# Two feed-forward stages with low-rank experts on one Trainium2 core: the narrow product in three float32r matmuls

## The chip, the core and the metric

The kernel runs on one core of a Trainium2 chip. The metric is the device time of one execution in microseconds (us); lower is better. The engines named here are TensorE (PE in the profile; PEld are its weight loads), VectorE (DVE), ScalarE (ACT), GpSimd (POOL) and the queue of SyncE (SP), which issues the transfers.

## The reference

Two mixture layers with low-rank experts stand one behind the other, on 1024 tokens of width 512, and their result is added to the input. Cut to what matters:

```python
# first layer, with a language bias on the logits
logits = x @ Wr.T + 5.0 * one_hot(language)
gates  = softmax over the top two logits, zero elsewhere
y      = x @ W.T + 2.0 * sum_e gates[e] * ((x @ A[e].T) @ B[e].T)
# second layer, on y
p        = softmax(y @ W_gate.T)
adapted  = p - sigmoid(y @ W_thr.T + b_thr) / 8
weights  = max(adapted, 0) / their sum
out      = x + y @ W_base.T + b_base + 2.0 * sum_e weights[e] * ((y @ A2[e].T) @ B2[e].T)
```

There are 8 experts of rank 16, so each layer has 128 low-rank columns.

## The kernel before

The products of weights are folded ahead of the tokens. With M2 the second layer's low-rank, gate, threshold and base columns side by side (138 + 512 columns), the kernel forms F = W M2 (and adds an identity for the skip path) and G = B M2. Then `xn` = x F is the narrow part for each token tile (274 columns: 128 + 8 of the first layer, 138 of the second), `hg` is the first layer's low-rank activation times its gates, and y2 = x F2 + hg G on the 138 narrow columns is what the second layer's gates are worked out from. The output of a tile is x F + hg G + hw B2 on the 512 base columns.

There are T = 8 tiles of 128 tokens, in two groups of 4. Nearly every product is made in three matmuls: each operand is kept as a `_hi` part (a cast to float32r, on ScalarE) and a `_lo` part (the whole minus hi, on VectorE, helper `minus` at L501), and the helper `three` gives hi*hi, hi*lo and lo*hi, which `product` (L311) accumulates. The one exception is y2 (L412): it multiplies plain fp32 operands, `hgT` (the transposed hg) and `G_narrow` (138 columns), in one matmul for each tile.

The order of the work is written out by hand for each engine, with semaphores between them. For a group g: VectorE forms hg in `layer1_gates(g)` (a chain of small operations that ends in L574, which releases `hg_set`); PE transposes it (L382) into bank 2 or 3; ScalarE copies the bank twice (`hgT_copy`: plain into `hgT`, releasing `hg_sc`, and cast into `hgT_hi`, releasing `hg_hi`); PE forms y2 (`y2_group`, after `gn_sc` and `hg_sc`); VectorE subtracts for `hgT_lo` (`hgT_low`, releases `hg_lo`), adds y2 (`y2_sum`), and works out the second layer's gates (`layer2_shift`, `layer2_gates`), whose end L627 gives hw. On PE the base products `out_x(t)` (12 matmuls of 512 columns each) stand between these steps:

```python
transpose_hg(0); out_x(0); y2_group(0); out_x(1)
transpose_hg(1); out_x(2); y2_group(1); out_x(3)
transpose_hw(0); out_x(4); out_lora(0); out_lora(1); transpose_hw(1)
```

The last tile's output is made in two halves of 256 columns. G's narrow columns (`G_narrow`, plain) and its base columns (`G_hi`, `G_lo`) lie in tiles of their own; the lora products of `out_lora` read `G_hi`, `G_lo`, `hgT_hi` and `hgT_lo`.

Of the kernel before, what the change touches and what calls it, by code (L numbers as in the profile page):

```python
# [29 lines left out]
F32R = mybir.dt.float32r  # L30
# [3 lines left out]
P = 128  # L34
# [8 lines left out]
def adaln_ffn_kernel(nc, xT, itok, W, M1T, M2T, B1, B2T, b_base, b_thr, out):  # L43
    CHUNKS, _, K, CT = xT.shape
    _, Q, D = W.shape
    O = out.shape[1]
# [4 lines left out]
    N2 = M2T.shape[2] - O  # L51
    T = CHUNKS * CT // P
    TC = CT // P
    GROUP = 4
    PAIR = 2
    NX = N1 + N2
    NF = NX + O
    CUT = (N2 + O) // 4 * 2
    PART = [(0, CUT), (CUT, N2 + O)]
# [5 lines left out]
    with ctx:  # L65
        def sb(name, shape, dt=F32):
            return ctx.enter_context(nc.sbuf_tensor(name, shape, dt))

        def sem(name):
# [24 lines left out]
        F_lo = sb("F_lo", [P, K, NF], F32R)  # L94
        B1_hi = sb("B1_hi", [P, Q, ER], F32R)
        B1_lo = sb("B1_lo", [P, Q, ER], F32R)
        G_narrow = sb("G_narrow", [P, N2])
        G_hi = sb("G_hi", [P, O], F32R)
        G_lo = sb("G_lo", [P, O], F32R)
        B2T_hi = sb("B2T_hi", [P, O], F32R)  # L100
        B2T_lo = sb("B2T_lo", [P, O], F32R)
        hgT = sb("hgT", [P, T * P])
        hgT_hi = sb("hgT_hi", [P, T * P], F32R)
        hgT_lo = sb("hgT_lo", [P, T * P], F32R)
        hwT_hi = sb("hwT_hi", [P, T * P], F32R)
# [25 lines left out]
        bank = [ctx.enter_context(nc.psum_tensor(f"bank{i}", [P, 512], F32)) for i in range(8)]  # L131
        F_BANK = [[0, 1, 2, 3], [4, 5, 6, 7]]
        XN_BANK = [0, 1]
        G_BANK = [2, 3]
        TR_BANK = [2, 3]
        Y2_BANK = [0, 1]
# [13 lines left out]
        f_mm, xn_mm, g_mm, y2_mm, out_mm, hg_T, hw_T = map(sem, (  # L150
            "f_mm", "xn_mm", "g_mm", "y2_mm", "out_mm", "hg_T", "hw_T"))

        m2_hi, m1_hi, x_hi, f_hi, xn_sc, gn_sc, g_hi, hg_sc, hg_hi, hw_hi, exp1, exp2 = map(sem, (
            "m2_hi", "m1_hi", "x_hi", "f_hi", "xn_sc", "gn_sc", "g_hi", "hg_sc", "hg_hi", "hw_hi", "exp1", "exp2"))

        zeros_set, w_hi, w_lo, m2_lo, m1_lo, x_lo, f_lo, g_lo, hg_lo, hw_lo = map(sem, (
            "zeros_set", "w_hi", "w_lo", "m2_lo", "m1_lo", "x_lo", "f_lo", "g_lo", "hg_lo", "hw_lo"))
# [6 lines left out]
        def tok(t):  # L164
            return slice(t * P, (t + 1) * P)

        def group_tok(g):
            return slice(g * GROUP * P, (g + 1) * GROUP * P)
# [60 lines left out]
        @block.scalar  # L229
        def _(act):  # L230
            nc.scalar.preload_act_table(ACT.Exp)

            def copy(dst, src):

                return nc.scalar.copy(dst, src)  # L235

            for q in range(Q):
                for i, (a, b) in enumerate(PART):
                    act.wait_ge(ld_m2[q][i], 16)
                    copy(M2T_hi[:, q, a:b], M2T_sb[:, q, a:b]).then_inc(m2_hi, 1)  # L240
            for c in range(CHUNKS):
                act.wait_ge(ld_x[c], 16)
                copy(xT_hi[:, :, chunk_tok(c)], xT_sb[:, :, chunk_tok(c)]).then_inc(x_hi, 1)
                if c == 0:
                    act.wait_ge(ld_m1, 16)
                    copy(F_hi[:, :, 0:N1], M1T_sb[:, :, :]).then_inc(m1_hi, 1)

            def f_part(i, k):

                a, b = PART[i]  # L250
                act.wait_ge(f_mm, i * K + k + 1)
                copy(F_hi[:, k, N1 + a:N1 + b], bank[F_BANK[i][k]][:, 0:b - a]).then_inc(f_hi, 1)

            for k in range(K):
                f_part(0, k)

            def xn_copy(t):

                act.wait_ge(xn_mm, t + 1)
                copy(xn[:, t, :], bank[XN_BANK[t % 2]][:, 0:NX]).then_inc(xn_sc, 1)  # L260

            def hgT_copy(g):

                act.wait_ge(hg_T, g + 1)
                copy(hgT[:, group_tok(g)], bank[TR_BANK[g]][:, :]).then_inc(hg_sc, 1)
                copy(hgT_hi[:, group_tok(g)], bank[TR_BANK[g]][:, :]).then_inc(hg_hi, 1)

            def exp_gap(g):

                act.wait_ge(gap_set, g + 1)  # L270
                nc.scalar.activation(egap[:, g * GROUP:(g + 1) * GROUP], gap[:, g * GROUP:(g + 1) * GROUP],
                                     ACT.Exp).then_inc(exp1, 1)

            def exp_shifted(g):

                act.wait_ge(shift_set, 2 * (g + 1))
                nc.scalar.activation(ex[:, g * GROUP:(g + 1) * GROUP, :], shifted[:, g * GROUP:(g + 1) * GROUP, :],
                                     ACT.Exp).then_inc(exp2, 1)

            def hwT_copy(g):  # L280

                act.wait_ge(hw_T, g + 1)
                copy(hwT_hi[:, group_tok(g)], bank[TR_BANK[g]][:, :]).then_inc(hw_hi, 1)

            for t in range(GROUP):
                f_part(1, t)
                xn_copy(t)
            exp_gap(0)

            act.wait_ge(g_mm, 1)  # L290
            copy(G_narrow[:, :], bank[G_BANK[0]][:, 0:N2]).then_inc(gn_sc, 1)
            copy(G_hi[:, 0:CUT - N2], bank[G_BANK[0]][:, N2:CUT]).then_inc(g_hi, 1)
            act.wait_ge(g_mm, 2)
            copy(G_hi[:, CUT - N2:O], bank[G_BANK[1]][:, 0:N2 + O - CUT]).then_inc(g_hi, 1)
            for t in range(GROUP, T):
                xn_copy(t)
            hgT_copy(0)
            exp_gap(1)
            hgT_copy(1)
            exp_shifted(0)  # L300
            hwT_copy(0)
            exp_shifted(1)
            hwT_copy(1)
# [3 lines left out]
        def _(pe):  # L307
# [6 lines left out]
            def three(a_hi, a_lo, b_hi, b_lo):  # L314
                return [(a_hi, b_hi), (a_hi, b_lo), (a_lo, b_hi)]
# [84 lines left out]

            def y2_group(g):

                pe.wait_ge(gn_sc, 1)
                pe.wait_ge(hg_sc, g + 1)
                for j in range(g * GROUP // PAIR, (g + 1) * GROUP // PAIR):

                    if j < 2:
                        pe.wait_ge(xn_sc, T - 1 + j)
                    else:
                        pe.wait_ge(y2_set, j - 1)  # L410
                    for i in range(PAIR):
                        last = nc.tensor.matmul(bank[Y2_BANK[j % 2]][:, i * N2:(i + 1) * N2],  # L412
                                                hgT[:, tok(PAIR * j + i)], G_narrow[:, :], start=True, stop=True)
                    last.then_inc(y2_mm, 1)

            def out_x(t):
# [21 lines left out]
            def lora(dst, t, cols):  # L438

                product(dst,  # L440
                        three(hgT_hi[:, tok(t)], hgT_lo[:, tok(t)], G_hi[:, cols], G_lo[:, cols])
                        + three(hwT_hi[:, tok(t)], hwT_lo[:, tok(t)], B2T_hi[:, cols], B2T_lo[:, cols]),
                        first=False).then_inc(out_mm, 1)

# [45 lines left out]
        def _(dve):  # L490
            steps = [0]

            def link(ins):

                steps[0] += 1
                ins.then_inc(step_done, 1)
                dve.wait_ge(step_done, steps[0])

            def minus(lo, whole, hi):

                return nc.vector.tensor_tensor(lo, whole, hi.bitcast(F32), ALU.subtract)  # L501

            def over_experts(v):
                return v.unsqueeze(2).broadcast_to([P, v.shape[1], E])
# [37 lines left out]
            dve.wait_ge(iota_set, 1)  # L542
            link(nc.vector.tensor_tensor(spoken[:, :, :], over_experts(itok_sb[:, :]), expert[:, :, :], ALU.is_equal))

            def layer1_gates(g):

                s = slice(g * GROUP, (g + 1) * GROUP)
# [5 lines left out]
                if g == 0:  # L553
                    dve.wait_ge(rank_set, 1)
                link(nc.vector.tensor_tensor(ranked1[:, s, :], tied1[:, s, :], rank[:, s, :], ALU.mult))
                link(nc.vector.tensor_reduce(pick1[:, s], ranked1[:, s, :], AX.X, ALU.max))
                link(nc.vector.tensor_tensor(first[:, s, :], rank[:, s, :], over_experts(pick1[:, s]), ALU.is_equal))
                link(nc.vector.scalar_tensor_tensor(rest[:, s, :], first[:, s, :], MASKED, logit[:, s, :],
                                                    ALU.mult, ALU.add))
                link(nc.vector.tensor_reduce(top2[:, s], rest[:, s, :], AX.X, ALU.max))  # L560
# [13 lines left out]
                nc.vector.tensor_tensor(hg[:, s, :].rearrange("p t (e r) -> p t e r", e=E),  # L574
                                        xn[:, s, 0:ER].rearrange("p t (e r) -> p t e r", e=E),
                                        over_rank(g1[:, s, :]), ALU.mult).then_inc(hg_set, 1)

            def hgT_low(g):
                dve.wait_ge(hg_hi, g + 1)
                minus(hgT_lo[:, group_tok(g)], bank[TR_BANK[g]][:, :], hgT_hi[:, group_tok(g)]).then_inc(hg_lo, 1)  # L580

            def hwT_low(g):
                dve.wait_ge(hw_hi, g + 1)
# [51 lines left out]
                                        ALU.add).then_inc(out_set, 1)  # L635

            layer1_gates(0)
            dve.wait_ge(g_hi, 1)
            minus(G_lo[:, 0:CUT - N2], bank[G_BANK[0]][:, N2:CUT], G_hi[:, 0:CUT - N2]).then_inc(g_lo, 1)
            dve.wait_ge(g_hi, 2)  # L640
            minus(G_lo[:, CUT - N2:O], bank[G_BANK[1]][:, 0:N2 + O - CUT], G_hi[:, CUT - N2:O]).then_inc(g_lo, 1)
            layer1_gates(1)
            hgT_low(0)
            y2_sum(0)
            layer2_shift(0)
            layer2_gates(0)
            hgT_low(1)
            y2_sum(1)
            layer2_shift(1)
            hwT_low(0)  # L650
# [61 lines left out]
```

## Time and profile before

| | |
|---|---|
| runs | 79.03, 78.89, 78.33 us; median 78.89 us |
| span of the profiled execution | 77.8 us |
| PE busy, PE weight loads busy | 73.6 us (95%), 67.5 us (87%) |
| VectorE, ScalarE, GpSimd busy | 42.1 us, 20.3 us, 6.1 us |
| instructions | 1191 |

The span runs from the first to the last instruction of the profiled execution. The timed runs hold some time around it: the median is 1.1 us above the span. A matmul's record in the trace is longer than its share of PE's time, since matmuls are pipelined; what one costs is read from the distance of two starts, or from the chain of work that ended last, where pieces lie end to end. A plain fp32 matmul leaves two records with a weight load each, so the 8 matmuls of y2 stand there as 16 records.

### The profile page before, as it was taken

The numbers are of one execution on the slowest core, as the hardware profiler recorded it, in microseconds if no ns is written. First come the engines' busy times: TensorE is split into PE (matmuls) and PEld (weight loads), VectorE is DVE, ScalarE is ACT, GpSimd is POOL, SyncE is SP. The second block draws the span as 40 slices with busy tenths as digits, with TensorE's granted clock in tenths as the row PEclk, the third lists the DMA queues.
The fourth block names the chain that finished last, engine by engine and source line by source line (L and its number), as shares of the span: only waits on it lengthen the run. The fifth ranks groups of instructions, "written<-read, shape, count | busy, mean of one in ns | idle before, by whom it ended". The sixth has DMA issues, their size and how long they took to land.

```text
span 77.8 us, 1191 instructions
## 1 busy us (share of the span) xinstructions
PE 73.6 (95%) x447; PEld 67.5 (87%) x447; DVE 42.1 (54%) x120; ACT 20.3 (26%) x43; POOL 6.1 (8%) x13
## 2 busy tenths in 40 slices
PE   4979999999999999999999999999999999999960
PEld 4959999999999999999989888888888888998850
DVE  0069497681399848860188938946836030303470
ACT  6216144677533540423340050003003000000000
POOL 5100000000796000000000000000000000000000
PEclk9999999999999999999999999999999999999999
DMA  0799999998000000000000000000003303030365
GB/s 11 189 319 320 286 341 387 350 354 280 25 0 0 0 0 0 8 4 0 0 0 0 0 0 0 0 0 0 8 0 135 135 0 135 0 135 0 135 233 172
DMA packets 6004, 7.70 MB, mean 99 GB/s; under 512 B 752, under 2 KB 4080, under 8 KB 6000
## 3 DMA queue, kind: packets, MB, share of 16 engines
q1 hardware_dynamic: 6000, 7.65, 29.5%
q8 instruction: 3, 0.05, 0.3%
q14 instruction: 1, 0.01, 0.0%
HBM read 5.55 MB, written 2.10 MB: 98 GB/s over the span
## 4 chain that ended last, share of the span: by engine, by line
PE 90%; DMA 4%; DVE 1%; SPq 1%; issue 0%
PE bank L311 63%; PE bank L326 22%; DMA W_sb<-in_W_dram 4%; PE bank L412 2%; PE bank L382 2%; DVE W_hi L512 1%; DVE xT_sb L660 1%; SPq L180 1%; PE bank L333 0%
## 5 line engine op out<-in xcount | busy, mean ns | idle before, releaser
L311 PE MATMUL bank<-F_hi,xT_hi 128*128 128x274 f32 (+2 forms) x68 | 23.1, 339 | 0.0
L311 PE MATMUL bank<-F_hi,xT_lo 128*128 128x274 f32 (+2 forms) x68 | 22.6, 332 | 0.0
L311 PE MATMUL bank<-F_lo,xT_hi 128*128 128x274 f32 (+2 forms) x68 | 22.6, 332 | 0.0
L311 PEld LDWEIGHTS bank<-F_hi,xT_lo 128*128 128x128 f32 x68 | 12.8, 189 | 1.2
L311 PEld LDWEIGHTS bank<-F_lo,xT_hi 128*128 128x128 f32 x68 | 12.9, 189 | 1.0
L311 PEld LDWEIGHTS bank<-F_hi,xT_hi 128*128 128x128 f32 x68 | 12.8, 189 | 1.0
L634 DVE TENSOR_TENSOR xT_sb<-bank,b_sb 128x512 f32<-128x512 f32 x7 | 4.8, 690 | 10.9 <-PE bank L311 10.9
L326 PE MATMUL bank<-M2T_lo,W_hi 128*128 128x324 f32 (+1 forms) x32 | 10.6, 340 | 0.0
L326 PE MATMUL bank<-M2T_hi,W_lo 128*128 128x324 f32 (+1 forms) x32 | 10.4, 334 | 0.0
L326 PE MATMUL bank<-M2T_hi,W_hi 128*128 128x324 f32 (+1 forms) x32 | 6.6, 358 | 0.6 <-DVE W_hi L512 0.6
L326 PEld LDWEIGHTS bank<-M2T_lo,W_hi 128*128 128x128 f32 x32 | 6.8, 214 | 0.0
L326 PEld LDWEIGHTS bank<-M2T_hi,W_lo 128*128 128x128 f32 x32 | 6.7, 211 | 0.0
L501 DVE TENSOR_TENSOR xT_lo<-xT_sb,xT_hi 128x1024 fp32r<-128x1024 f32 x4 | 5.9, 1498 | 1.5 <-ACT xT_hi L235 1.5
L326 PEld LDWEIGHTS bank<-M2T_hi,W_hi 128*128 128x128 f32 x32 | 5.9, 224 | 0.8 <-DVE W_hi L512 0.8
L501 DVE TENSOR_TENSOR F_lo<-bank,F_hi 128x324 fp32r<-128x324 f32 (+1 forms) x8 | 3.5, 487 | 3.7 <-ACT F_hi L235 3.7
L235 ACT COPY xn<-bank 128x274 f32<-128x274 f32 x8 | 3.1, 389 | 8.8 <-PE bank L311 8.8
L235 ACT CAST M2T_hi<-M2T_sb 128x324 fp32r<-128x324 f32 (+1 forms) x8 | 3.5, 465 | 6.6 <-DMA M2T_sb<-in_M2T_dram 6.6
L235 ACT CAST xT_hi<-xT_sb 128x1024 fp32r<-128x1024 f32 x4 | 4.2, 1048 | 2.5 <-DMA xT_sb<-in_xT_dram 2.5
L321 PE MATMUL bank<-zeros 128*128 128x128 bf16 x32 | 3.6, 313 | 1.0 <-DVE zeros L509 1.0
L512 DVE CAST W_hi<-W_sb 128x512 fp32r<-128x512 f32 x4 | 1.7, 426 | 4.8 <-DMA W_sb<-in_W_dram 4.7
L321 PEld LDWEIGHTS bank<-zeros 128*128 128x128 bf16 x32 | 3.3, 148 | 1.0 <-DVE zeros L509 1.0
L235 ACT CAST hwT_hi<-bank 128x512 fp32r<-128x512 f32 x2 | 1.2, 586 | 11.0 <-PE bank L382 11.0
(93 smaller groups left out, 95.6 us busy)
## 6 DMA issues: line engine op xcount, KB each, us to landing
xT_sb<-in_xT_dram SPq DMA_DIRECT2D x4, 512.0 KB, 8.1
out_dram<-xT_sb SPq DMA_DIRECT2D x7, 256.0 KB, 2.0
W_sb<-in_W_dram SPq DMA_DIRECT2D x4, 256.0 KB, 4.8
M2T_sb<-in_M2T_dram SPq DMA_DIRECT2D x4, 163.0 KB, 4.7
M2T_sb<-in_M2T_dram SPq DMA_DIRECT2D x4, 162.0 KB, 3.9
M1T_sb<-in_M1T_dram SPq DMA_DIRECT2D x1, 272.0 KB, 6.8
B_sb<-in_B_dram SPq DMA_DIRECT2D x1, 256.0 KB, 9.4
B2T_sb<-in_B2T_dram SPq DMA_DIRECT2D x1, 256.0 KB, 7.1
```

The costliest lines, as they stand in the source:

```text
L180: sp.dma_start(M2T_sb[:, q, a:b], M2T[:, q, a:b]).then_inc(ld_m2[q][i], 16)
L235: return nc.scalar.copy(dst, src)
L311: mm = nc.tensor.matmul(dst, lhsT, rhs, start=first and n == 0, stop=last and n == len(terms) - 1)
L321: nc.tensor.matmul(bank[0][:, 0:P], zeros[:, :], zeros[:, :], start=True, stop=True)
L326: return nc.tensor.matmul(bank[F_BANK[i][k]][:, 0:b - a], W_part[:, q, k * P:(k + 1) * P], M2T_part[:, q, a:b], start=first, stop=last)
L382: last = nc.tensor.transpose(bank[TR_BANK[g]][:, i * P:(i + 1) * P], h[:, g * GROUP + i, :], ident[:, :])
L412: last = nc.tensor.matmul(bank[Y2_BANK[j % 2]][:, i * N2:(i + 1) * N2], hgT[:, tok(PAIR * j + i)], G_narrow[:, :], start=True, stop=True)
L501: return nc.vector.tensor_tensor(lo, whole, hi.bitcast(F32), ALU.subtract)
L512: nc.vector.tensor_copy(W_hi[:, q, :], W_sb[:, q, :]).then_inc(w_hi, 1)
L634: nc.vector.tensor_tensor(out_sb[:, t, :], bank[OUT_BANK[t % RING]][:, :], b_sb[:, :], ALU.add).then_inc(out_set, 1)
L660: nc.vector.tensor_tensor(out_sb[:, T - 1, half], bank[HALF_BANK[h]][:, 0:HALF], b_sb[:, half], ALU.add).then_inc(out_set, 1)
```

## The change

`G_narrow`, `hgT` and the semaphores `gn_sc` and `hg_sc` are gone. G is kept whole in `G_hi` and `G_lo` (6 unused columns, 138 narrow, 512 base), and each tile's y2 is `three` matmuls of 138 columns over `hgT_hi`, `hgT_lo` and the narrow columns of `G_hi`, `G_lo`. `y2_group` waits for `g_lo` and `hg_lo`, both released by VectorE, in place of `gn_sc` and `hg_sc`, both released by ScalarE.

```diff
     NX = N1 + N2
+    GAP = -N2 % 16
...
-        G_narrow = sb("G_narrow", [P, N2])
-        G_hi = sb("G_hi", [P, O], F32R)
-        G_lo = sb("G_lo", [P, O], F32R)
+        G_hi = sb("G_hi", [P, GAP + N2 + O], F32R)
+        G_lo = sb("G_lo", [P, GAP + N2 + O], F32R)
...
-        hgT = sb("hgT", [P, T * P])
...
                 act.wait_ge(hg_T, g + 1)
-                copy(hgT[:, group_tok(g)], bank[TR_BANK[g]][:, :]).then_inc(hg_sc, 1)
                 copy(hgT_hi[:, group_tok(g)], bank[TR_BANK[g]][:, :]).then_inc(hg_hi, 1)
...
             act.wait_ge(g_mm, 1)
-            copy(G_narrow[:, :], bank[G_BANK[0]][:, 0:N2]).then_inc(gn_sc, 1)
-            copy(G_hi[:, 0:CUT - N2], bank[G_BANK[0]][:, N2:CUT]).then_inc(g_hi, 1)
+            copy(G_hi[:, GAP:GAP + CUT], bank[G_BANK[0]][:, 0:CUT]).then_inc(g_hi, 1)
             act.wait_ge(g_mm, 2)
-            copy(G_hi[:, CUT - N2:O], bank[G_BANK[1]][:, 0:N2 + O - CUT]).then_inc(g_hi, 1)
+            copy(G_hi[:, GAP + CUT:GAP + N2 + O], bank[G_BANK[1]][:, 0:N2 + O - CUT]).then_inc(g_hi, 1)
...
-                pe.wait_ge(gn_sc, 1)
-                pe.wait_ge(hg_sc, g + 1)
+                pe.wait_ge(g_lo, 1)
+                pe.wait_ge(hg_lo, g + 1)
...
                     for i in range(PAIR):
-                        last = nc.tensor.matmul(bank[Y2_BANK[j % 2]][:, i * N2:(i + 1) * N2],
-                                                hgT[:, tok(PAIR * j + i)], G_narrow[:, :], start=True, stop=True)
+                        own = tok(PAIR * j + i)
+                        last = product(bank[Y2_BANK[j % 2]][:, i * N2:(i + 1) * N2],
+                                       three(hgT_hi[:, own], hgT_lo[:, own], G_hi[:, GAP:GAP + N2], G_lo[:, GAP:GAP + N2]))
...
                 link(nc.vector.tensor_tensor(first[:, s, :], rank[:, s, :], over_experts(pick1[:, s]), ALU.is_equal))
+                if g == 1:
+                    hgT_low(0)
...
-            dve.wait_ge(g_hi, 1)
-            minus(G_lo[:, 0:CUT - N2], bank[G_BANK[0]][:, N2:CUT], G_hi[:, 0:CUT - N2]).then_inc(g_lo, 1)
-            dve.wait_ge(g_hi, 2)
-            minus(G_lo[:, CUT - N2:O], bank[G_BANK[1]][:, 0:N2 + O - CUT], G_hi[:, CUT - N2:O]).then_inc(g_lo, 1)
+            for i, (a, b) in enumerate(PART):
+                dve.wait_ge(g_hi, i + 1)
+                minus(G_lo[:, GAP + a:GAP + b], bank[G_BANK[i]][:, 0:b - a], G_hi[:, GAP + a:GAP + b]).then_inc(g_lo, 1)
             layer1_gates(1)
-            hgT_low(0)
             y2_sum(0)
             layer2_shift(0)
+            hgT_low(1)
             layer2_gates(0)
-            hgT_low(1)
             y2_sum(1)
```

The lora products read the same columns as before, now behind the offset GAP + N2 = 144.

On PE, between `out_x(0)` and `out_x(1)`, the four plain matmuls of the first group's y2 stood before:

```order
L311 MATMUL bank<-F_lo,xT_hi 128x512
L311 MATMUL bank<-F_hi,xT_lo 128x512
L412 MATMUL bank<-G_narrow,hgT 128x138 x4
L311 MATMUL bank<-F_hi,xT_hi 128x512
L311 MATMUL bank<-F_lo,xT_hi 128x512
```

With the change the same place of PE's order reads (the rows of three repeat for each of the four tiles):

```order
L308 MATMUL bank<-F_lo,xT_hi 128x512
L308 MATMUL bank<-F_hi,xT_lo 128x512
L308 MATMUL bank<-G_hi,hgT_hi 128x138
L308 MATMUL bank<-G_lo,hgT_hi 128x138
L308 MATMUL bank<-G_hi,hgT_lo 128x138
L308 MATMUL bank<-G_hi,hgT_hi 128x138
L308 MATMUL bank<-G_lo,hgT_hi 128x138
L308 MATMUL bank<-G_hi,hgT_lo 128x138
```

Four matmuls of 138 columns have become twelve; nothing else on PE has moved, and the second group's y2 changes in the same way.

On VectorE, the end of the second group's `layer1_gates` and what follows it stood so before (the first subtraction of `hgT_lo` comes behind hg):

```order
L573 TENSOR_TENSOR g<-gate 128x32
L574 TENSOR_TENSOR hg<-xn,g 128x512
L501 TENSOR_TENSOR hgT_lo<-bank,hgT_hi 128x512
L591 TENSOR_TENSOR y<-bank,xn 128x276 x2
L601 TENSOR_REDUCE top<-y 128x4
L602 TENSOR_SCALAR negated<-y,bthr_sb 128x4
L604 TENSOR_SCALAR shifted<-negated 128x4
L606 TENSOR_TENSOR shifted<-y,top 128x4x8
L613 TENSOR_SCALAR den<-ex 128x4
```

With the change, the first group's subtraction stands 14 operations earlier, inside `layer1_gates(1)`:

```order
L558 TENSOR_REDUCE pick<-ranked 128x4
L559 TENSOR_TENSOR first<-rank,pick 128x32
L499 TENSOR_TENSOR hgT_lo<-bank,hgT_hi 128x512
L562 SCALAR_TENSOR_TENSOR rest<-first,logit 128x32
L564 TENSOR_REDUCE top<-rest 128x4
```

And the second group's stands ahead of `layer2_gates(0)`, where it stood behind it:

```order
L578 TENSOR_TENSOR hg<-xn,g 128x512
L591 TENSOR_TENSOR y<-bank,xn 128x276 x2
L601 TENSOR_REDUCE top<-y 128x4
L602 TENSOR_SCALAR negated<-y,bthr_sb 128x4
L604 TENSOR_SCALAR shifted<-negated 128x4
L606 TENSOR_TENSOR shifted<-y,top 128x4x8
L499 TENSOR_TENSOR hgT_lo<-bank,hgT_hi 128x512
L613 TENSOR_SCALAR den<-ex 128x4
```

VectorE has as many operations as before; both subtractions come earlier in its order.

## Rows read from the trace of the kernel before

**Rows 1.** Page: PE's busy time, share and instructions; granted clock in 40 slices.

```profile
PE 73.6 (95%) x447; PEld 67.5 (87%) x447; DVE 42.1 (54%) x120; ACT 20.3 (26%) x43; POOL 6.1 (8%) x13
...
PEclk9999999999999999999999999999999999999999
```

**Rows 2.** Page: the chain that ended last, shares of the span by line.

```profile
PE bank L311 63%; PE bank L326 22%; DMA W_sb<-in_W_dram 4%; PE bank L412 2%; PE bank L382 2%; DVE W_hi L512 1%; DVE xT_sb L660 1%; SPq L180 1%; PE bank L333 0%
```

**Rows 3.** The chain's pieces in time order: start us, length us, what, records.

```profile
19.59 0.24 PE bank L333 x5
...
38.10 0.44 PE bank L382 x4
38.54 2.79 PE bank L311 x12
41.33 0.94 PE bank L412 x8
...
48.29 0.94 PE bank L412 x8
```

**Rows 4.** Groups by form: line, engine, shapes, count | busy us, mean ns of one.

```profile
L412 PE MATMUL bank<-G_narrow,hgT 128*128 128x138 f32 x16 | 2.2, 281 | 0.0
...
L412 PEld LDWEIGHTS bank<-G_narrow,hgT 128*128 128x128 f32 x16 | 2.2, 190 | 0.2
...
L311 PEld LDWEIGHTS bank<-G_hi,hgT_lo 128*128 128x128 f32 x9 | 1.7, 188 | 0.3
...
L382 PEld LDWEIGHTS bank<-ident,hg 128*128 128x128 f32 x8 | 1.0, 140 | 0.1
...
L333 PEld LDWEIGHTS bank<-ident_bf 128*128 128x128 bf16 x5 | 0.2, 97 | 0.1
```

**Rows 5.** PE's timeline (start us, length us), 256 columns: first and last of 24.

```profile
66.56 0.28 PE L311 MATMUL bank<-F_hi,xT_hi 128*128 128x256 f32 x1
...
69.30 0.28 PE L311 MATMUL bank<-F_hi,xT_lo 128*128 128x256 f32 x1
```

**Rows 6.** Timeline around the first group's y2, all engines.

```profile
38.56 0.19 DVE L549 SCALAR_TENSOR_TENSOR logit<-spoken,xn 128x32 f32<-128x32 f32 x1 [4.20 <-ACT xn L235]
38.58 0.59 ACT L235 COPY hgT<-bank 128x512 f32<-128x512 f32 x1
...
39.68 0.19 DVE L557 TENSOR_TENSOR first<-rank,pick 128x32 f32<-128x32 f32 x1
...
39.91 0.19 DVE L558 SCALAR_TENSOR_TENSOR rest<-first,logit 128x32 f32<-128x32 f32 x1
...
40.93 1.13 PEld L412 LDWEIGHTS bank<-G_narrow,hgT 128*128 128x128 f32 x8
...
42.62 0.69 DVE L574 TENSOR_TENSOR hg<-xn,g 128x512 f32<-128x512 f32 x1
...
43.23 0.68 DVE L501 TENSOR_TENSOR hgT_lo<-bank,hgT_hi 128x512 fp32r<-128x512 f32 x1
...
43.84 0.79 DVE L591 TENSOR_TENSOR y<-bank,xn 128x276 f32<-128x276 f32 x2
...
44.66 0.59 PEld L382 LDWEIGHTS bank<-ident,hg 128*128 128x128 f32 x4
```

**Rows 7.** Timeline around the second group's y2, all engines.

```profile
45.52 0.59 ACT L235 COPY hgT<-bank 128x512 f32<-128x512 f32 x1 [4.77 <-PE bank L382]
...
46.77 0.17 DVE L613 TENSOR_SCALAR den<-ex 128x4 f32<-128x4 f32 x1 [1.29 <-ACT ex L277]
...
47.90 1.12 PEld L412 LDWEIGHTS bank<-G_narrow,hgT 128*128 128x128 f32 x8
...
48.82 0.69 DVE L627 TENSOR_TENSOR hw<-y,g 128x512 f32<-128x512 f32 x1
...
51.62 0.59 PEld L382 LDWEIGHTS bank<-ident,hw 128*128 128x128 f32 x4
```

More of the change, by code:

```diff
@@ L151, in adaln_ffn_kernel @@
             "f_mm", "xn_mm", "g_mm", "y2_mm", "out_mm", "hg_T", "hw_T"))
-        m2_hi, m1_hi, x_hi, f_hi, xn_sc, gn_sc, g_hi, hg_sc, hg_hi, hw_hi, exp1, exp2 = map(sem, (
-            "m2_hi", "m1_hi", "x_hi", "f_hi", "xn_sc", "gn_sc", "g_hi", "hg_sc", "hg_hi", "hw_hi", "exp1", "exp2"))
+        m2_hi, m1_hi, x_hi, f_hi, xn_sc, g_hi, hg_hi, hw_hi, exp1, exp2 = map(sem, (
+            "m2_hi", "m1_hi", "x_hi", "f_hi", "xn_sc", "g_hi", "hg_hi", "hw_hi", "exp1", "exp2"))
         zeros_set, w_hi, w_lo, m2_lo, m1_lo, x_lo, f_lo, g_lo, hg_lo, hw_lo = map(sem, (
@@ L440, in lora @@
                 product(dst,
-                        three(hgT_hi[:, tok(t)], hgT_lo[:, tok(t)], G_hi[:, cols], G_lo[:, cols])
+                        three(hgT_hi[:, tok(t)], hgT_lo[:, tok(t)], G_hi[:, GAP + N2:][:, cols], G_lo[:, GAP + N2:][:, cols])
                         + three(hwT_hi[:, tok(t)], hwT_lo[:, tok(t)], B2T_hi[:, cols], B2T_lo[:, cols]),
@@ L543, in _, with hgT_low @@
             link(nc.vector.tensor_tensor(spoken[:, :, :], over_experts(itok_sb[:, :]), expert[:, :, :], ALU.is_equal))
+            def hgT_low(g):
+                dve.wait_ge(hg_hi, g + 1)
+                minus(hgT_lo[:, group_tok(g)], bank[TR_BANK[g]][:, :], hgT_hi[:, group_tok(g)]).then_inc(hg_lo, 1)
             def layer1_gates(g):
@@ L576, in layer1_gates @@
                                         over_rank(g1[:, s, :]), ALU.mult).then_inc(hg_set, 1)
-            def hgT_low(g):
-                dve.wait_ge(hg_hi, g + 1)
-                minus(hgT_lo[:, group_tok(g)], bank[TR_BANK[g]][:, :], hgT_hi[:, group_tok(g)]).then_inc(hg_lo, 1)
             def hwT_low(g):
```

## Prediction, made before the changed kernel had run

> **What bounds the kernel now.** I read the page's busy times first. PE is busy 95% of the span, VectorE 54%, ScalarE 26%, and the granted clock is full in all 40 slices [rows 1], which is the 2.4 GHz level. Then the chain that ended last: 63% of the span is L311, 22% L326, and the y2 matmuls at L412 and the transposes at L382 have 2% each [rows 2]. The chain's pieces lie end to end on PE around y2: a transpose piece ends at 38.54, `out_x(0)` ends at 41.33, the first y2 follows with 0.94 us and the second one from 48.29 with 0.94 us [rows 3]. So PE is a queue without a gap here, and every nanosecond of PE's work that is added or removed at y2 appears at the end, unless PE also comes to wait. The question is therefore the price of one float32r matmul of 138 columns, and whether VectorE is in time.
>
> **What is removed.** Two groups of four plain fp32 matmuls, 8 records and 0.94 us each [rows 3]: 1.88 us, or 0.235 us a matmul and 0.1175 us a record. Each record has a weight load of its own (16 loads beside 16 matmul records) [rows 4].
>
> **What is added on PE.** 8 tiles by 3 = 24 float32r matmuls of 138 columns, each with a load of 128x128. The trace has no float32r matmul below 256 columns, so its price p is bounded by neighbours.
> - By columns alone: 24 matmuls of 256 columns start 66.56 to 69.30, 2.74 us over 23 distances, 0.119 us each [rows 5]. The 512-column ones take 2.79/12 = 0.2325 us [rows 3]. The slope is (0.2325 - 0.119)/256 = 0.44 ns a column, and 118 columns fewer than 256 give 0.119 - 0.052 = 0.067 us. That is the lowest p.
> - By the load: a load of a float32r operand has a record of 188 ns, of the plain fp32 one 190 ns, of a bf16 one 97 ns [rows 4]. Whatever part of such a record is latency, the fp32 and float32r loads occupy the path some 91 ns longer than bf16, so 0.091 us is a floor for p if loads can't overlap each other. On the other side, plain fp32 records with a load of the same length follow each other at 0.1175 us [rows 3, 4], so the load takes no more than that. The transposes, whose load has 140 ns, take 0.44/4 = 0.110 us [rows 3, 4]. The load thus sets p between 0.091 and 0.1175.
>
> I take the load as the limit: 138 columns fill only 0.067 us and can't cover it. Inside those bounds I take 0.112, midway between their middle (0.104) and the 256-column row (0.119), since that row shows that load and columns of about that length just cover each other. The Trainium skill, "TensorE: Matmul & The Clock Gate", section "LDWEIGHTS (loading the stationary operand)", gives a load as its columns divided by 1.2 GHz, 107 ns for 128; with that as p the added work would be 2.56 us and the net +0.68. The bf16 load's 97 ns record, which holds latency as well, is already shorter than that, so the rule can only hold for the 4-byte loads.
>
> PE's sum: 24 x 0.112 = 2.69 us, less 1.88, is **+0.81 us**, half of it at each group. The bounds of the load give +0.30 (0.091) and +0.94 (0.1175). Reading the first operand's hi part for two matmuls in a row saves nothing: the 256-column products do so too, and hold a load for each matmul.
>
> **ScalarE.** It loses a copy of hgT in each group (0.59 us [rows 6, 7]) and one of `G_narrow`. Nothing is gained by that alone: PE no longer waits for these copies. Its cast of `hgT_hi` now begins where the plain copy did, at 38.58 and ends by 39.17 [rows 6].
>
> **VectorE, first group.** PE's wait moves from ScalarE's first copy to VectorE's subtraction. `first` starts at 39.68, the next operation at 39.91 [rows 6]; the cast has ended by then (39.17), so the subtraction starts at 39.91 with no wait and ends 0.68 later, at 40.59. PE pulls the first y2 load at 40.93 [rows 6]: 0.34 us to spare, cost nothing. If the cover were gone, PE would wait by what is missing, one for one. Queued behind the subtraction is the rest of `layer1_gates(1)`; it moves by the distance at which the next operation follows, 43.84 - 43.23 = 0.61 us [rows 6]. hg of the second group then ends at 42.62 + 0.69 + 0.61 = 43.92, and PE takes it at 44.66 plus 0.40 for the longer y2: 1.14 us to spare. `y2_sum(0)` starts at 43.84 as before, since the same 0.61 us has gone from in front of it. The wider subtraction for G_lo (324 columns for 186) falls before 38.56, where VectorE has been idle for 4.20 us [rows 6]: nothing.
>
> **VectorE, second group.** The transposes come 0.40 later, so the cast starts at about 45.92 in place of the plain copy's 45.52 and ends at 46.51 [rows 7]; the subtraction runs 46.55 to 47.23, PE needs it at 47.90 + 0.40 = 48.30: 1.07 us to spare. Behind it `den` starts at 47.17 instead of 46.77 [rows 7], which delays hw by 0.40: 48.82 + 0.69 + 0.40 = 49.91, where PE takes it at 51.62 + 0.81 = 52.43 [rows 7]. Nothing. The transfers are not touched; stores follow PE.
>
> **Sum.** The profiled span becomes 77.8 + 0.81 = 78.6 us, and with the 1.1 us that the runs' median has around the span, 78.89 + 0.81 = 79.7 us.
>
> **The rivals.**
> 1. *A matmul this narrow loses the float32r rate* and streams four passes like plain fp32: p = 0.235 us, the removed matmul's own price. 24 x 0.235 = 5.64, less 1.88, is +3.76: 82.65 us. For it: the trace shows float32r only at 256 columns and more, at about a quarter of plain fp32's price per column (0.119/256 against 0.235/138: 0.46 against 1.70 ns). Against it: the prices at 256 and 512 columns lie on one line, with no sign of a step. 13%.
> 2. *The load hides* (the case on the other side, not slower): loads overlap, or most of the 188 ns is latency, and the columns set the price, 0.067 us. 24 x 0.067 = 1.61, less 1.88, is -0.27: 78.6 us. It decides at p = 1.88/24 = 0.078 us; up to p = 0.091 the time is at most 79.2. For it: a bf16 stream at L333 runs at 0.24/5 = 0.048 us with records of 97 ns [rows 3, 4], so a load record is longer than what it occupies. Against it: the 91 ns that 4-byte loads have on top look like throughput. 15%. The Trainium skill, same page, section "Back-to-back issue gap", gives 81 ns for a stream of load and matmul pairs at 128 columns; with it the net would be 24 x 0.081 - 1.88 = +0.06 us. No row here shows a pair at that pace with a 4-byte load.
> 3. *PE waits for VectorE* in the first group. It decides when the subtraction ends after 40.93, that is 0.34 us later than worked out; a semaphore's way to PE takes part of that. With 0.3 us of wait on top the time is 80.0 us. Against it: every start above is from the trace, and nothing ahead of the subtraction changes. 4%.
>
> **How the numbers follow.** The load as limit has 68%: predicted 79.7 us, its own range 79.2 to 79.9 before the scatter of the medians (the runs differ by 0.7 us). The range for 8 in 10 leaves out rival 1 and a little of the scatter: 78.6 (rival 2) to 80.2. One per cent, about what a measurement of this kernel can tell from no change, is 0.79 us; my forecast lies right on it, and p decides: above 0.111 slower. Half of the 68% goes to slower with rival 1 and rival 3, 0.51; within 1% the other half and nearly all of rival 2, 0.46; faster by over 1% would need p below 0.045, less than the columns alone: 0.03.
>
> **What would show it.** In the changed profile 24 matmul and 24 load records of 138 columns; each group's y2 as a chain piece of 12 records and about 1.34 us instead of 0.94. A piece of 2.82 us is rival 1, one of 0.80 rival 2. Rival 3 would be an idle time of PE or PEld ahead of the first y2 with `hgT_lo` as releaser. The chain should still be PE nearly throughout, and no wait for `hg_set`, `hg_lo` or `hw_set` should stand on PE. The prediction is wrong if a y2 matmul costs other than 0.091 to 0.1175 us, or if the base products (0.2325 us each) change their pace after the narrow ones.

## The result and the profile after

| | before | after |
|---|---|---|
| median of 22 runs | 79.03 us | 79.97 us |
| ratio, 95% interval | | 1.0112 (1.0077 to 1.0148) |
| span of the profiled execution | 77.8 us | 77.9 us |
| PE records | 447 | 455 |
| from the first transpose to VectorE's last operation | 37.07 us | 37.88 us |

The change costs 1.1%, 0.89 us on 79.03. Each kernel has faster and slower runs, some 2% apart at the most; the ratio compares the faster ones alone, the medians are over all. The page of the changed kernel, its busy times (as in [rows 1]):

```profile
PE 72.6 (93%) x455; PEld 66.0 (85%) x455; DVE 42.3 (54%) x120; ACT 19.2 (25%) x40; POOL 6.0 (8%) x13
```

The two spans hide the loss. The chain of the changed kernel (start us, length us, what, records), to be held against [rows 3], shows where it is:

```profile
21.37 16.03 PE bank L308 x120
37.40 0.44 PE bank L379 x4
37.83 6.92 PE bank L308 x36
...
45.19 6.92 PE bank L308 x36
...
75.28 0.42 DVE xT_sb L658
```

A piece of 36 records is base product, y2 and base product in one, since all three now come from the same line. 6.92 less twice 2.79 is 1.34 us for the 12 narrow matmuls, where 0.94 stood: +0.40 a group. From 37.40 to 75.28 there are 37.88 us, where the kernel before has 37.07 from its transposes at 38.10 to VectorE's last operation, which its chain starts at 75.17:

```profile
75.17 0.42 DVE xT_sb L660
```

The difference is 0.81 us. That the transposes start 0.70 us earlier than before comes from the first stage, which differed from one profiled execution to the next (below).

The narrow matmuls one by one, PE's timeline of the changed kernel (start us, length us):

```profile
40.52 0.27 PE L308 MATMUL bank<-G_lo,hgT_hi 128*128 128x138 f32 x1
...
41.64 0.27 PE L308 MATMUL bank<-G_hi,hgT_lo 128*128 128x138 f32 x1
```

These are the second and the last of the first group's twelve: 1.12 us over ten distances, 0.112 us each. VectorE around it, from the timeline, to be held against [rows 6, 7]:

```profile
39.20 0.69 DVE L499 TENSOR_TENSOR hgT_lo<-bank,hgT_hi 128x512 fp32r<-128x512 f32 x1
...
40.23 0.19 PEld L308 LDWEIGHTS bank<-G_hi,hgT_hi 128*128 128x128 f32 x1
...
45.84 0.69 DVE L499 TENSOR_TENSOR hgT_lo<-bank,hgT_hi 128x512 fp32r<-128x512 f32 x1 [1.08 <-ACT hgT_hi L234]
46.45 0.16 DVE L613 TENSOR_SCALAR den<-ex 128x4 f32<-128x4 f32 x1
...
48.50 0.69 DVE L627 TENSOR_TENSOR hw<-y,g 128x512 f32<-128x512 f32 x1
```

The first subtraction ends at 39.89 and PE's load comes at 40.23, 0.34 us later, as worked out from the rows of before.

### The profile page after: what moved, and what is told of

The parts are those of the page before. It is cut to its first block, busy times and chain, and to the rows that moved or that the text cites. A ratio compares the mean times of both kernels' runs of the same rounds, so it can differ in the third digit from the quotient of the medians.

```text
span 77.9 us, 1205 instructions
## 1 busy us (share of the span) xinstructions
PE 72.6 (93%) x455; PEld 66.0 (85%) x455; DVE 42.3 (54%) x120; ACT 19.2 (25%) x40; POOL 6.0 (8%) x13
## 4 chain that ended last, share of the span: by engine, by line
PE 69%; DMA 13%; SPq 10%; ACT 2%; issue 1%; DVE 1%
PE bank L308 67%; DMA xT_sb<-in_xT_dram 13%; SPq L179 4%; PE bank L379 2%; SPq L181 2%; SPq L185 2%; ACT xT_hi L234 1%; SPq L182 1%; SPq L183 1%; DVE F_lo L499 1%; DVE xT_sb L658 1%; ACT F_hi L234 0%
## 5 line engine op out<-in xcount | busy, mean ns | idle before, releaser
L323 PE MATMUL bank<-M2T_lo,W_hi 128*128 128x324 f32 (+1 forms) x32 | 9.7, 314 | 0.0
L323 PE MATMUL bank<-M2T_hi,W_lo 128*128 128x324 f32 (+1 forms) x32 | 9.6, 311 | 0.0
L323 PE MATMUL bank<-M2T_hi,W_hi 128*128 128x324 f32 (+1 forms) x32 | 5.8, 318 | 0.9 <-DVE W_hi L510 0.7
L323 PEld LDWEIGHTS bank<-M2T_hi,W_hi 128*128 128x128 f32 x32 | 4.9, 189 | 1.4 <-DVE W_hi L510 0.9
L323 PEld LDWEIGHTS bank<-M2T_hi,W_lo 128*128 128x128 f32 x32 | 6.0, 189 | 0.0
L323 PEld LDWEIGHTS bank<-M2T_lo,W_hi 128*128 128x128 f32 x32 | 6.0, 188 | 0.0
L308 PE MATMUL bank<-G_lo,hgT_hi 128*128 128x138 f32 (+2 forms) x17 | 5.5, 325 | 0.0
L308 PE MATMUL bank<-G_hi,hgT_lo 128*128 128x138 f32 (+2 forms) x17 | 5.5, 324 | 0.0
L308 PE MATMUL bank<-G_hi,hgT_hi 128*128 128x138 f32 (+2 forms) x17 | 5.4, 318 | 0.0
```

The lines of the kernel that those rows point to most:

```text
L308: mm = nc.tensor.matmul(dst, lhsT, rhs, start=first and n == 0, stop=last and n == len(terms) - 1)
L323: return nc.tensor.matmul(bank[F_BANK[i][k]][:, 0:b - a], W_part[:, q, k * P:(k + 1) * P], M2T_part[:, q, a:b], start=first, stop=last)
```

## The experiments

The measure is the stretch from the first transpose's start to the start of VectorE's last operation in the chain, since it leaves the first 38 us out: 37.07 us before, 37.88 after.

| kernel | stretch, us | ratio to before (95%) |
|---|---|---|
| moved only | 37.07 | 1.0033 (0.998 to 1.0085) |
| two terms | 36.92 | 0.9998 (0.9946 to 1.005) |
| 64 columns | 37.87 | 1.0067 (1.0012 to 1.0121) |
| 200 columns | 37.87 | 1.0141 (1.0059 to 1.0223) |
| joint | 37.06 | 0.9991 (0.9944 to 1.0037) |
| interleaved | 37.88 | 1.0114 (1.0048 to 1.0181) |
| old place | 46.97 | 1.1224 (1.113 to 1.1318) |
| plain, 64 columns | 36.96 | one run, no ratio |
| bf16 | 36.82 | 0.9937 (0.9874 to 1.0) |
| bf16 split | 36.82 | 0.9936 (0.988 to 0.9993) |

**Is it the matmuls or the move?** The kernel before, with both subtractions moved and the wait added:

```diff
                 pe.wait_ge(hg_sc, g + 1)
+                pe.wait_ge(hg_lo, g + 1)
...
+                if g == 1:
+                    hgT_low(0)
...
             layer1_gates(1)
-            hgT_low(0)
             y2_sum(0)
             layer2_shift(0)
+            hgT_low(1)
             layer2_gates(0)
-            hgT_low(1)
```

> The kernel before with plain fp32 y2, but with both subtractions for hgT_lo at their new places on VectorE and PE's y2 waiting for hg_lo as well. Theory (the matmuls cost it all, moving and waiting cost nothing): y2 stays 0.94 us a group, no wait on PE, time ratio to before 1.000 (within 0.3%). Rival (the new place or the new wait carries part of the loss): PE idle ahead of y2, or a later transpose; ratio up to 1.011.

The stretch is that of before to the hundredth (75.39 - 38.32), and y2 has its 0.94 us in the chain:

```profile
38.32 0.44 PE bank L382 x4
...
41.54 0.94 PE bank L413 x8
...
75.39 0.42 DVE xT_sb L662
```

The ratio's interval reaches from 0.998 to 1.0085 and by itself excludes little; the trace shows that the move costs PE nothing.

**Is the loss paid for each matmul?** Two terms instead of three:

```diff
-   three(hgT_hi[:, own], hgT_lo[:, own], G_hi[...], G_lo[...])
+   three(hgT_hi[:, own], hgT_lo[:, own], G_hi[...], G_lo[...])[:2]
```

> The changed kernel with two of the three matmuls for each tile of y2: lo times hi is left out, so y2 is less exact. Theory (each narrow float32r matmul costs one weight load, 0.112 us): each group's chain piece falls from 1.34 to 0.89 us, 16 x 0.112 = 1.79 us in all, 0.90 us below the changed kernel and 0.09 below the one before; ratio to before 0.999. Rival (a fixed cost of the switch or of a wait, not of the matmuls): less than 0.3 us below the changed kernel, ratio above 1.007.

```profile
38.04 6.45 PE bank L308 x32
```

6.45 less twice 2.79 is 0.87 us for 8 matmuls, 0.109 each. The whole loss is gone. There is no fixed cost of the switch.

**Does the price follow the columns?** 64 columns for two of the three terms, and 200 for all:

```diff
+   matmul(left[:, 0:64], hgT_hi[:, own], G_lo[:, GAP:GAP + 64], ...)
+   matmul(left[:, 0:64], hgT_lo[:, own], G_hi[:, GAP:GAP + 64], ...)
```

```diff
+   product(bank[...][:, i * N2:i * N2 + 200], three(..., G_hi[:, GAP:GAP + 200], G_lo[:, GAP:GAP + 200]))
```

> The changed kernel with hi*hi of y2 on all 138 columns, but hi*lo and lo*hi on the first 64 columns only (the correction of the other 74 is left out). Theory (the load sets the price): nothing changes, 1.34 us a group, ratio to before 1.011. Rival (columns set the price, at 0.44 ns a column as between 256 and 512): 16 matmuls x 74 columns x 0.44 ns = 0.52 us less, 1.08 us a group, ratio 1.005. Rival (a narrow matmul makes four passes): 64 columns cost far less than 138, over 0.9 us less in all.

> The changed kernel with all 24 matmuls of y2 on 200 columns instead of 138; the 62 extra columns are not used. Theory (the load sets the price as long as it is longer than the columns, 200 of which take 0.119 - 56 x 0.00044 = 0.094 us): still 0.112 us each, 1.34 us a group, ratio to before 1.011. Rival (columns): 24 x 62 x 0.44 ns = 0.65 us more, 1.66 us a group, ratio 1.019.

At 64 columns, the second tile in the chain:

```profile
41.47 0.14 PE bank L411
41.61 0.08 PE bank L412
41.69 0.11 PE bank L413
```

A tile takes 0.14 + 0.08 + 0.11 = 0.33 us, three times 0.11. At 200 columns:

```profile
37.60 6.92 PE bank L308 x36
```

6.92 again. At 64, 138 and 200 columns a float32r matmul has one price, and both rivals are out: by columns the stretch would differ by 0.52 + 0.65 us between the two runs, and it is 37.87 us in both. The ratio 1.0067 of the first is below the 1.011 expected, but its interval (to 1.0121) holds it; the interval of the second holds the rival's 1.019 as well, so it is the trace that decides.

**Is it the number of matmuls?** Two matmuls, and so two loads, for three matmuls' worth of columns:

```diff
+   matmul(at[:, i * N2:(i + 2) * N2], hgT_hi[:, own], G_hi[:, GAP:GAP + 2 * N2], start=True, stop=False)
+   matmul(at[:, i * N2:(i + 1) * N2], hgT_lo[:, own], G_hi[:, GAP:GAP + N2], start=False, stop=True)
```

> The changed kernel with two matmuls for each tile of y2: hi times 276 columns of G_hi in one, and lo times hi on 138. It streams as many columns as the three (414) with one load fewer; hi*lo is left out, the second 138 columns are not used. Theory (price = the longer of own columns and the next load): 276 columns take 0.128 us, 138 take 0.112, 0.240 a tile, 0.96 us a group for 1.34, ratio to before about 1.001. Rival (the columns are what is paid): 414 columns as before, 1.34 us a group, ratio 1.011.

```profile
40.15 0.12 PE bank L411
...
40.34 0.17 PE bank L411
40.51 0.07 PE bank L412
...
41.07 2.82 PE bank L308 x12
```

41.07 + 2.82 - 40.15, less the base product's 2.79, is 0.95 us a group. The same 414 columns a tile in two matmuls instead of three are as cheap as plain fp32: what is paid goes with the number of matmuls, each of which has its load, and not with the columns.

**How far ahead does a load run?** The first group's narrow matmuls between wide ones:

```diff
-            y2_group(0)
-            out_x(1)
+            for n, (dst, a, b, first, stop, end) in enumerate(narrow):
+                mm = nc.tensor.matmul(dst, a, b, start=first, stop=stop)
...
+                nc.tensor.matmul(bank[OUT_BANK[1]][:, :], wide[n][0], wide[n][1], start=n == 0, stop=False)
```

> The changed kernel with the first group's 12 narrow matmuls placed alternately between the 12 wide ones of the base product behind them; same work, nothing left out. Theory A (the loads run at most one matmul ahead, so a narrow matmul still has to wait for the next load): base product, y2 and base product together stay 6.92 us, ratio to before 1.011. Theory B (loads run further ahead, so a wide neighbour of 0.2325 us can hide the narrow one's load): a narrow matmul falls to its columns' 0.067 us, 12 x 0.045 = 0.54 us less, 6.38 us, ratio 1.004. VectorE gets the first y2 some 2.4 us later, which the 2.5 us to spare ahead of the transpose of hw cover.

```profile
37.65 2.79 PE bank L308 x12
40.43 0.06 PE bank L484
...
40.77 0.07 PE bank L484
40.84 0.28 PE bank L487
...
44.56 0.44 PE bank L379 x4
```

44.56 - 37.65 = 6.91 us. The narrow one takes its own 0.07 us, but the wide one behind it takes 0.28 instead of 0.2325. That fits a load that runs at most one matmul ahead: the wide one had to wait for a load that the narrow one was too short to cover. So in these runs a matmul costs the longer of its own columns and the next matmul's load, and a wide neighbour further off doesn't help. Theory B fell.

**Was the move needed?** The changed kernel with both subtractions where they were:

```diff
-                if g == 1:
-                    hgT_low(0)
...
+            hgT_low(0)
             y2_sum(0)
             layer2_shift(0)
-            hgT_low(1)
             layer2_gates(0)
+            hgT_low(1)
```

> The changed kernel with both subtractions for hgT_lo back at their places of before on VectorE; same work. Theory: PE's first y2 load is due at 40.93 on the clock of the trace before and the subtraction ends at 43.9, so PE waits about 3.0 us; the second group's subtraction stands behind the gates of the second layer and ends some 1.4 us after PE wants it. About 4.4 us over the changed kernel, near 84.4 us, ratio to before about 1.067, with PE idle behind hgT_lo. Rival (the waits hide behind other PE work or the move was not needed): within 0.5 us of the changed kernel.

It took 88.6 us, 4 us more than that. The chain; VectorE's first subtraction and the load of PE that waited for it; and PE's timeline behind the first wait:

```profile
40.66 2.68 issue
43.34 7.29 PE bank L308 x24
...
53.83 1.46 issue
55.29 5.93 PE bank L308 x24
```

```profile
42.55 0.68 DVE L499 TENSOR_TENSOR hgT_lo<-bank,hgT_hi 128x512 fp32r<-128x512 f32 x1
43.30 0.28 PEld L308 LDWEIGHTS bank<-G_hi,hgT_hi 128*128 128x128 f32 x1 [3.09 <-issue]
```

```profile
45.50 0.41 PE L308 MATMUL bank<-G_lo,hgT_hi 128*128 128x138 f32 x1
45.72 0.41 PE L308 MATMUL bank<-G_hi,hgT_lo 128*128 128x138 f32 x1
...
47.31 0.63 PE L308 MATMUL bank<-F_hi,xT_hi 128*128 128x512 f32 x1
47.74 0.63 PE L308 MATMUL bank<-F_lo,xT_hi 128*128 128x512 f32 x1
```

The load comes 0.07 us after the subtraction's end at 43.23. The waits are 2.68 + 1.46 = 4.14 us, near the 4.4 expected. The 24 matmuls behind the first one take 7.29 us instead of 1.34 + 2.79 = 4.13, and those behind the second 5.93: another 3.16 + 1.80 = 4.96 us. Together that is 9.10, and the stretch grew by 46.97 - 37.88 = 9.09. The busy table by windows shows the granted clock there:

```profile
44.00:48.00 4.00, 4.00 (x15) 3.61 (x16) 1.56 (x6) 0.00 (x0) 0.00 (x0) 0.50 0.00 0
...
56.00:60.00 4.00, 4.00 (x16) 3.35 (x16) 1.57 (x6) 0.00 (x0) 0.00 (x0) 0.57 0.02 4
```

(The last three columns are granted clock, DMA share and GB/s.) Behind PE's idle time of 2.68 us its clock was at half, the 1.2 GHz level, and a wide matmul took 0.43 us and a narrow one 0.21. Behind the idle time of 1.46 us it was at half again for most of the stretch from 56 to 60. The expectation had the waits and left the clock out; the clock cost more than they did.

**Does a plain fp32 record have the same floor?** The kernel before with 64 of 138 columns, the other 74 left out:

```diff
-   matmul(bank[...][:, i * N2:(i + 1) * N2], hgT[...], G_narrow[:, :], ...)
+   matmul(bank[...][:, i * N2:i * N2 + 64], hgT[...], G_narrow[:, 0:64], ...)
```

> The kernel before with each plain fp32 matmul of y2 on 64 columns instead of 138 (the other 74 columns of y2 get stale values in their place). Theory (each of the two records of a plain matmul has a load of the same length as a float32r one): a record can't go below 0.112 us, 0.90 us a group for 0.94. Rival (a plain fp32 matmul is paid by columns): 0.94 x 64/138 = 0.44 us a group.

```profile
40.94 0.84 PE bank L412 x8
41.78 2.84 PE bank L311 x12
```

0.84 + 2.84 - 2.79 = 0.89 us for 8 records, 0.111 each. Yes: at 138 columns the plain records (0.1175) lie just above it, so there the two loads of plain fp32 were all but covered.

**Is it the 4-byte load or any load?** The 24 matmuls on bf16 copies:

```diff
...
+   for _ in range(3):
+       matmul(bank[...][:, i * N2:(i + 1) * N2], hgT_b[:, own], G_b[:, 0:N2], start=True, stop=True)
```

> The changed kernel with the 24 narrow matmuls of y2 on bf16 copies of hg and G (138 columns, same count and order; each tile's bf16 product is made three times over and the last one stands, so y2 is only of bf16 precision). ScalarE makes one more copy a group. Theory (the price of 0.112 us is the load of 4-byte operands, and a bf16 load is shorter than the columns): a matmul costs its columns, at most 0.067 us, so a group takes at most 11 x 0.067 plus the 0.112 for the 4-byte load of the base product behind it, 0.85 us for 1.34, ratio to before about 0.999. Rival (any load of 128x128, or a floor of a matmul, sets 0.112): 1.34 us a group, ratio 1.011.

```profile
40.10 0.73 PE bank L415 x12
40.84 2.83 PE bank L312 x12
```

```profile
L415 PEld LDWEIGHTS bank<-G_b,hgT_b 128*128 128x128 bf16 x24 | 1.4, 98 | 0.5 <-issue 0.5
```

0.73/12 = 0.061 us a matmul with a load record of 98 ns: the same count, order and columns at little more than half the price. The floor belongs to the 4-byte operands. The second line bears on whether it is their load. Suppose that each 4-byte matmul held PE for at least 0.112 us behind its own start, whatever was loaded: the runs at 64 and 200 columns, the joint and the interleaved one would have come out the same. But the base product behind the bf16 matmuls would then take its 2.79 us, and it takes 2.83. The load's account gives 11 x 0.061 + 0.112 = 0.78 us for this y2, and the trace has 0.73 + 2.83 - 2.79 = 0.77. So the 0.112 us is paid ahead of a 4-byte matmul, where its load stands. No run had such a matmul without its load.

By the Trainium skill, "TensorE: Matmul & The Clock Gate", section "Back-to-back issue gap", the gap of a single warm matmul is N/2.4 + 2.5 ns, an estimate of 60 ns for 138 columns, and a stream of load and matmul pairs takes about 81 ns at 128 columns. The bf16 row, 61 ns, agrees with the first and lies below the second; the float32r rows, 112 ns, lie above both.

**A version on this.** y2 from bf16 hi and lo parts in three matmuls, with one more cast and one more subtraction a group; the subtractions for `hgT_lo` stand where they stood in the kernel before:

```diff
+                copy(hgT_b[:, group_tok(g)], bank[TR_BANK[g]][:, :])
...
+                nc.vector.tensor_tensor(hgT_c[:, group_tok(g)], bank[TR_BANK[g]][:, :], hgT_b[:, group_tok(g)], ALU.subtract)
...
+   product(bank[...][:, i * N2:(i + 1) * N2], three(hgT_b[:, own], hgT_c[:, own], G_b[:, 0:N2], G_c[:, 0:N2]))
```

> A version meant to beat both kernels: y2 from bf16 hi and lo parts of hg and of G's narrow columns in three matmuls (an exactness of about 16 bits of the operands, where plain fp32 keeps them all), the float32r parts for the output kept. ScalarE makes a second cast a group, VectorE a second subtraction a group; the float32r subtractions stand at their places of before. Theory (the bf16 load is hidden, the matmul costs its columns): 0.79 us a group as with the bf16 run, 0.30 us below the kernel before in all, ratio 0.996; the 0.61 us that VectorE has on top for each added subtraction is covered by its spare time. Rival (VectorE is late with hg of the second group or with hw): PE idle ahead of a transpose, ratio above 1.000.

```profile
38.30 6.35 PE bank L315 x36
```

6.35 less twice 2.79 is 0.77 us a group, and no wait of PE in the stretch. It is 0.25 us below the kernel before in the stretch (0.3%), at a lower exactness of y2; the ratio's interval ends just below 1. It is the only version meant for use that came out below both, and below the kernel before by less than 1%.

## Why the prediction held, and where it missed

**The sum** was right: the net was forecast as +0.81 us, and the stretch shows 0.81; the ratio gives 0.89 on 79.03. The predicted 79.7 us was within 0.3 of the 79.97. That the load sets p, and that p is near 0.112, both held: the load's bounds, 0.091 and 0.1175, held the 0.112 that was measured. The runs at 64 and 200 columns and the joint one show that the columns are not the cause, and the bf16 run points to the 4-byte load. The reason for its size, "midway" between two rows, was a choice and no finding; that it hit to the nanosecond is luck. The Trainium skill, "TensorE: Matmul & The Clock Gate", section "LDWEIGHTS (loading the stationary operand)", gives a load as its columns divided by 1.2 GHz, an estimate of 107 ns for 128 columns. The trace's 112 ns at full clock lies near it; the 0.21 us at the granted 0.50 and the 0.061 us of a bf16 matmul with its load don't, and there the measurement decides.

**Rival 1**, four passes, fell at 64, 138 and 200 columns. **Rival 2**, a hidden load, fell with the 0.112 us itself, and the interleaved run shows that a wide neighbour further off doesn't hide a load either. Its observation that a record is longer than what it occupies was right, 190 ns for 112. **Rival 3**, PE waiting for VectorE, didn't occur, and the run with the old place shows that the cover was worth 9 us, 4.14 of waiting and 4.96 of work at the lower clock.

**VectorE and ScalarE** went as worked out. The times of this trace lie 0.70 us earlier, so the second subtraction's predicted 46.55 reads 45.85 here (measured 45.84), `den`'s 47.17 reads 46.47 (46.45), and the end of hw's 49.91 reads 49.21 (48.50 + 0.69 = 49.19).

**Missed: "The profiled span becomes 77.8 + 0.81 = 78.6 us".** It was 77.9. Missed with it: that "the chain should still be PE nearly throughout". PE has 69% of it:

```profile
PE 69%; DMA 13%; SPq 10%; ACT 2%; issue 1%; DVE 1%
```

The first 38 us differ between executions. The same product of the first stage in PE's timeline, before and after the change:

```profile
8.29 0.47 PE L326 MATMUL bank<-M2T_hi,W_lo 128*128 128x324 f32 x1
8.56 0.47 PE L326 MATMUL bank<-M2T_lo,W_hi 128*128 128x324 f32 x1
```

```profile
7.18 0.31 PE L323 MATMUL bank<-M2T_hi,W_lo 128*128 128x324 f32 x1
7.33 0.31 PE L323 MATMUL bank<-M2T_lo,W_hi 128*128 128x324 f32 x1
```

0.27 us apart in the profiled execution of before, 0.15 in that of after. PE comes early in the second and then waits 0.7 us for `F_lo`; the chain leads back through that wait to the load of xT. The change by itself doesn't bring this: of the changed kernel's variants, those with two terms, with 64 columns and with the bf16 split have the first piece of before (15.82 us for 120 records), the others that of after (16.03 to 16.05). The kernel before and its two variants all have 15.82, so whether it also has executions of the other kind is not shown. A sum that is made for one stretch must be held against that stretch, not against a span.

The chances had slower at 0.51 and within 1% at 0.46: the result, 1.12% with an interval from 0.77 to 1.48, lies as close to that line as was said.

## What to carry to other kernels

Count 4-byte weight loads before splitting a product into float32r terms: with 128x128 weights a float32r matmul cost 0.112 us at 64, 138 and 200 columns here, so three of them, 0.336 us, lose to one plain fp32 matmul (two loads, 0.235 us) at 138 columns. An estimate: if plain fp32 goes on at its 0.235/138 = 1.70 ns a column, they break even near 200 columns; no run tested it. Joining narrow products that share the stationary operand saved a load each here, though in that run hi*lo was left out, and a joined part lands in columns of its own that something must add. bf16 parts are cheaper still, where their exactness will do. And when a wait moves to a busier engine, move its producer ahead in that engine's order: that was free here, and leaving it out would have cost another 9 us.

## What the runs showed that was not expected

- A float32r load is hidden as far as the one matmul ahead of it is long, and the rest shows on its own matmul: behind a narrow matmul a wide one took 0.28 instead of 0.2325 us, and the first narrow one behind a wide one only 0.06.
- The narrow matmuls went from 0.112 us at the full clock to 0.21 at the granted 0.50, so the load's time doubles with the halved clock, as the columns' does (0.43 for 0.2325 us).
- The clock was the larger price of VectorE's being late: with the old place, 4.14 us of waiting were followed by 4.96 us that the same matmuls took longer.
- In the profiled execution of before, PE's clock row shows full from 5 to 10 us, while 324 columns took 0.27 us, in the same ratio to 0.15 as the 0.43 to the 0.2325 us of the wide ones at the granted 0.50. The likely reading is the lower level without a record of it; no run tested that.
